# The attention's residual added by VectorE, layer-norm roots begun by ScalarE, and another order of work

## The chip, the cores and the metric

The program runs on all 8 cores of one Trainium2 chip, each core with one sequence of 256 tokens of width 128; the cores do the same work and exchange nothing. The metric is the device time of the slowest core, in microseconds (us): 614.37 us, the median of three runs (613.84 to 614.5). Each core has TensorE (PE in the profile; its weight loads are PEld), VectorE (DVE), ScalarE (ACT), GpSimd (POOL) and a queue for transfers (SP).

## The reference, cut to what matters

All in float32. A linear attention and a residual come first, then a stack F1 of six layers, one sliding-window attention B with gates, and a stack F2 with the six layers again. Each layer of a stack is an attention with windows of 32 tokens and then a feed-forward:

```python
def l2norm(t):
    return t / jnp.maximum(jnp.linalg.norm(t, axis=-1, keepdims=True), 1e-12)

def attn_layer(x, Wqkv, qs, ksc, Wo):
    q, k, v = (sh(t) for t in jnp.split(x @ Wqkv, 3, -1))   # 16 heads of 64
    q = l2norm(q) * qs                                       # one root per token and head
    k = l2norm(k) * ksc
    ...                                                      # rotation by position, both scaled
    out = local_attention(q, k, v)
    return out @ Wo

def ffn_layer(x, g, bln, W1, b1, W2, b2):
    mu = x.mean(-1, keepdims=True)
    var = ((x - mu) ** 2).mean(-1, keepdims=True)
    xn = (x - mu) / jnp.sqrt(var + 1e-05) * g + bln          # one root per token
    a, gate = jnp.split(xn @ W1 + b1, 2, -1)
    return a * jax.nn.gelu(gate, approximate=False) @ W2 + b2
```

In a layer the sum of x and its attention goes into the feed-forward, and the sum of that and the feed-forward is the next x. Half of the channels is shifted by one token ahead of each part, which the kernel does by writing 64 of the 128 channels one column further on.

## The kernel before, in words

**Units.** The 256 tokens are two tiles of 128. A unit is one tile of one attention layer: 13 attention layers (6 of F1, B, 6 of F2) make 26 units, 24 of them with a feed-forward. Unit n needs the input that unit n-2 (same tile, layer before) leaves, and keys and values of the neighbouring tile. So two units are always in flight: while unit n projects, rotates and scores, unit n-1 (called m) weights its values, projects out, normalises and runs its feed-forward.

**Order.** Each engine runs one list of steps written out by hand, once for every turn of `for step in STEPS`; a step whose unit does not exist in that turn is left out. All synchronisation is by semaphores. An engine does nothing behind an instruction that waits. A turn of steady state lasts some 21 us.

**One unit along its path.** `project_qk(n, 0..3)` on PE makes k (0, 1) and q (2, 3) in banks pj0 and pj1, in turn; ACT squares them (`take_squares`), DVE adds the squares by head (`sum_squares`) and multiplies by the tables of the rotation (`turn`), POOL adds the two parts (`turn_add`). `qk_root(n, g, i)`, with g = 0 for k and 1 for q, is the inverse root of 16 sums per token in nine small steps i = 0..8 on DVE, each behind the one before it by a semaphore. `turn_norm` on POOL multiplies by the root. `transpose_qk(n, 0..3)` on PE turns the four quarters into tp0 and tp1, and `drain_qk(n, 0..3)` on ACT copies them out; `project_v(n, 0..1)` makes v; `scores_mask` writes the mask into sc0 or sc1, and `scores` adds the scores. `scores(n, 0)` waits for the first three drains. Then `scores_max`, `scores_less_max` (DVE), `exps` (ACT), `weight_sums`, `invert_sums` (DVE), `normalise` (POOL), `transpose_weights` (DVE), `place_own` (POOL) and `place_before` (ACT). In the turn after it: `values(m, 0..1)` (PE), `outputs(m, 0..1)` (ACT copies PSUM to oT), `out_proj(m, 0..1)` (PE).

**The residual and the layer norm (the part that the change touches).** `out_proj(m, 0)` begins with `add_to_y`: two float32 products with the identity (L383), each on 64 channels, write x into the bank of the sum, and the eight products of the output projection (L541) add to it. `set_mid` on ACT (L767) copies the bank, in two halves, into x_mid. `mid_centre` (L370) takes the mean off; `mid_squares` (ACT, L677) squares; `mid_var` (L376, L378) makes the variance; `mid_root(m, 0..5)` are six small steps on DVE of one column each (L846, L903, L849, L903, L908, L855): a guess from the bits of the number, a Newton step and a cubic step. `mid_spread` (L388) spreads the root over the bank, `mid_keep`, `ffn_scale` (L1056) and `ffn_offset` (L1063) on DVE make xn. Then `ffn_hidden(m, 1)` (gate half) and `(m, 0)` (L555) on PE, `gelu` on ACT (L785), `ffn_gated` on DVE (L1070), `ffn_out` on PE (L567) and `set_next` on ACT (L778), which writes the input of unit m+2.

**Where things stand in the orders.** PE: `out_proj`, then transposes 0 and 1, `mid_centre`, mask 1, `project_v(n, 0)`, `mid_var`, mask 0, transpose 2, `project_v(n, 1)`, `mid_spread`, scores 0, `ffn_hidden(m, 1)`, transpose 3, `ffn_hidden(m, 0)`, scores 1, `ffn_out`. ACT: `outputs(m, 1)`, `set_mid`, drain 0, `mid_squares`, drains 1 and 2, `take_v(n, 0)`, gelu 0, drain 3, gelu 1 and 2, `exps(n, 0)`, `set_next`. DVE: root of k, `sum_squares(n, 3)`, `turn(n, 2)`, root of q, `turn(n, 3)`, `mid_root`, `mid_keep`, `ffn_scale`, `ffn_offset`, `scores_max(n, 0)`. ScalarE holds one set of function tables at a time, and Gelu and Exp are in different sets: two loads in each turn, placed by the compiler.

Of the kernel before, what the change touches and what calls it, by code (L numbers as in the profile page):

```python
# [10 lines left out]
ALU = mybir.AluOpType  # L11
# [16 lines left out]
RSQRT_MAGIC = float(0x5F3759DF)  # L28
HCH = [(0, 128), (128, 128), (256, HID - 256)]
# [43 lines left out]
NORM_AT = {name: k for k, name in enumerate(NORMS)}  # L73

# [10 lines left out]
ROOT_BY = -256.0 / 3.0  # L85
NEWTON_LESS, CUBIC_LESS, CUBIC_MORE = 3.0, 40.0 / 3.0, 80.0
# [5 lines left out]
QUARTIC = (-5.145508540303612, 10.804835347675473, -11.99754891588518, 8.987042049548803)  # L92
LN_STEPS, QK_STEPS = 6, 9
# [27 lines left out]
def layout(parts):  # L121
# [11 lines left out]
    ("a_wq", A_H), ("a_wk", A_H), ("a_wv", A_H), ("a_wo", D), ("ones", 128), ("tri", T + 128),  # L133
# [7 lines left out]
def build(nc):  # L141
# [10 lines left out]
    with ctx:  # L152
# [21 lines left out]
        a_wo, ones, tri = late_at("a_wo", A_H), late_at("ones", A_H), late_at("tri")  # L174
        mask = late_at("mask")
# [26 lines left out]
        rn_u = sb("rn_u", [128, 2 * H])  # L202
# [24 lines left out]
        rstd = sb("rstd", [128, 1])  # L227
# [31 lines left out]
        rn_x, rn_g, rn_t = ([a[:, H * i:H * (i + 1)] for a in (tp[0], sc[0])] for i in range(3))  # L259
# [26 lines left out]
        clamped = sem("clamped")  # L286
# [75 lines left out]
        def _(pe):  # L362
# [22 lines left out]
            def norm_spread(name):  # L385

                pe.wait_ge(rstd_steps, LN_STEPS * (NORM_AT[name] + 1))
                pe.matmul(pv_spread, rstd[:, 0:1].to_broadcast([128, 128]), spreader, start=True,  # L388
                          stop=True).then_inc(spread_done, 1)
# [253 lines left out]
            for step in STEPS:  # L643
                project_qk(step - 2, 1)
                project_qk(step - 2, 2)
                values(step - 3, 0)
                project_qk(step - 2, 3)
                values(step - 3, 1)
                out_proj(step - 3, 0)
# [731 lines left out]
```

## Time and profile before

| | |
|---|---|
| median of three runs | 614.37 us |
| profiled execution, slowest core: span from its first to its last instruction | 613.2 us |
| spans of the eight cores in it | 611.2 to 613.2 us |
| granted clock, mean of each core | 0.992 to 0.997 |
| busy: PE, DVE, ACT, POOL | 537.0, 477.4, 433.9, 368.8 us |

The profile gives no time of its own for that execution beyond the span. A busy share is read with care: PE's matrix products are shown with modelled ends that overlap. The order in time matters more: in the timeline each row has a start, the time until the last of its instructions ends, the engine, the line, out<-in, and in square brackets how long the engine was idle and what ended it. A float32 product is shown as two instructions (x2), and times within a row overlap.

### The profile page before, as it was taken

Reading aid. Unit: us, or ns where it says so; the run is one execution under the profiler, and the core shown is the slowest. Engines: PE = TensorE matmul, PEld = TensorE weight load, DVE = VectorE, ACT = ScalarE, POOL = GpSimd, SP = SyncE. Lnnn points to the kernel's source line nnn. Section 1 sums busy time; section 2 is a strip of 40 time slices with the busy share of each in tenths; the row PEclk is TensorE's granted clock in tenths of the full one; section 3 lists DMA queues with packets and bytes.
Section 4 is the critical chain, followed back from the end, with each engine's and each line's share of the span. In section 5 each row is a group of like instructions: output and inputs, shape, how many; then the busy total and the mean of one; then the engine's idle time right before and its main releaser. Section 6 shows DMA issues by size and latency. Waiting matters only on the chain.

```text
span 613.2 us, 14464 instructions; the slowest of 8 cores (611.2 to 613.2 us)
## 1 busy us (share of the span) xinstructions
PE 537.0 (88%) x5113; PEld 355.9 (58%) x5122; DVE 477.4 (78%) x1262; ACT 433.9 (71%) x850; POOL 368.8 (60%) x471
## 2 busy tenths in 40 slices
PE   8777899889889988988987888988898899889886
PEld 4335575557556755755743645755665566557554
DVE  2578889888988888896346788898889888888962
ACT  1136877787787778776855558778777877787772
POOL 6258558656855865683032665685577559557750
PEclk9898999999999999999999989999999999999999
DMA  8601022031021120210301310130320221100000
GB/s 251 219 1 69 2 83 92 3 105 69 17 91 69 71 86 20 71 70 2 105 25 46 106 67 3 71 106 1 106 71 2 105 71 70 37 2 2 1 7 4
DMA packets 6407, 36.78 MB, mean 60 GB/s; under 512 B 704, under 2 KB 1216, under 8 KB 2880
## 3 DMA queue, kind: packets, MB, share of 16 engines
q1 hardware_dynamic: 6336, 35.86, 17.0%
q8 instruction: 41, 0.67, 0.5%
q14 instruction: 30, 0.25, 0.1%
HBM read 35.73 MB, written 0.13 MB: 58 GB/s over the span
## 4 chain that ended last, share of the span: by engine, by line
PE 48%; POOL 14%; DVE 14%; ACT 13%; issue 8%; POOLq 0%; ACTq 0%; DVEq 0%
PE tp L460 7%; PE pj L445 7%; POOL dense L1237 7%; PE sc L486 5%; PE pj L432 5%; PE mm L541 5%; POOL rot L1250 4%; ACT L736 4%; ACT pr L736 4%; PE mm L555 3%; DVE sums L1020 3%; DVE turned L997 3%; PE pv L518 2%; POOL rot L1259 2%; DVE prT L1042 2%
## 5 line engine op out<-in xcount | busy, mean ns | idle before, releaser
L1224 POOL TENSOR_TENSOR pr<-pr,rs 128x512 f32<-128x512 f32 x52 | 54.1, 1042 | 186.7 <-DVE rs L1034 186.7
L432 PE MATMUL pj<-attn_w,x_in 128*128 128x512 f32 x192 | 107.9, 650 | 47.4 <-DVE turned L997 27.1
L1250 POOL TENSOR_TENSOR rot<-turned 128x512 f32<-128x512 f32 x96 | 121.1, 1272 | 14.7 <-DVE turned L997 11.6
L997 DVE TENSOR_TENSOR turned<-pj,tabs 128x1024 f32<-128x1024 f32 x96 | 116.3, 1211 | 5.1 <-ACT sq L705 3.6
L1259 POOL TENSOR_TENSOR rot<-rot,rn 128x512 f32<-128x512 f32 x96 | 99.0, 1042 | 10.9 <-DVE rn L858 8.1
L1237 POOL COPY dense<-prT 32x256 f32<-32x256 f32 x208 | 81.8, 393 | 10.6 <-DVE prT L1042 1.0
L432 PEld LDWEIGHTS pj<-attn_w,x_in 128*128 128x128 f32 x192 | 29.5, 192 | 95.9 <-DVE turned L997 50.9
L705 ACT ACTIVATE sq<-pj 128x512 f32<-128x512 f32 x96 | 57.4, 598 | 26.2 <-PE pj L432 25.0
L748 ACT ACTIVATE dense<-prT 32x256 f32<-32x256 f32 x156 | 64.7, 415 | 6.4 <-DVE prT L1042 4.5
L728 ACT ACTIVATE kT<-tp 64x512 f32<-64x512 f32 x104 | 61.3, 589 | 7.4 <-PE tp L460 6.2
L460 PE MATMUL tp<-early_sb,rot 128*128 128x128 f32 x416 | 61.9, 276 | 4.9 <-POOL rot L1259 4.9
L953 DVE TENSOR_REDUCE ssq<-sq 128x8 f32<-128x512 f32 x96 | 64.0, 667 | 0.3 <-ACT sq L705 0.3
L486 PE MATMUL sc<-kT,qT 128*32 128x128 f32 (+1 forms) x1664 | 56.2, 269 | 2.7 <-ACT qT L724 2.1
L1006 DVE TENSOR_REDUCE mx<-sc 128x8 f32<-128x512 f32 x52 | 36.0, 692 | 24.4 <-PE sc L486 24.4
L460 PEld LDWEIGHTS tp<-early_sb,rot 128*128 128x128 f32 x416 | 46.5, 140 | 13.8 <-POOL rot L1259 12.3
L541 PE MATMUL mm<-oT,attn_w 128*128 128x128 f32 x416 | 53.3, 281 | 0.0
L541 PEld LDWEIGHTS mm<-oT,attn_w 128*128 128x128 f32 x416 | 48.4, 191 | 4.3 <-issue 4.3
L486 PEld LDWEIGHTS sc<-kT,qT 128*32 128x32 f32 x1664 | 42.2, 109 | 13.7 <-ACT qT L724 10.9
L445 PE MATMUL pj<-attn_w,x_in 128*128 128x512 f32 x96 | 49.1, 592 | 0.0
L767 ACT ACTIVATE x_mid<-mm 64x128 f32<-64x128 f32 x48 | 13.1, 273 | 41.9 <-PE mm L541 41.3
L724 ACT ACTIVATE qT<-tp 128x512 f32<-128x512 f32 x52 | 31.1, 597 | 14.9 <-PE tp L460 12.5
L1020 DVE TENSOR_REDUCE sums<-pr 128x8 f32<-128x512 f32 x52 | 35.3, 678 | 7.4 <-ACT pr L736 7.3
(158 smaller groups left out, 971.9 us busy)
## 6 DMA issues: line engine op xcount, KB each, us to landing
attn_w<-attn_w SPq DMA_DIRECT2D x26, 1024.0 KB, 6.0
ffn_w<-ffn_w SPq DMA_DIRECT2D x12, 533.0 KB, 3.8
late_sb<-late SPq DMA_DIRECT2D x1, 1131.5 KB, 9.1
late_sb<-late SPq DMA_DIRECT2D x1, 416.0 KB, 6.2
early_sb<-early SPq DMA_DIRECT2D x1, 193.0 KB, 3.1
early_sb<-early SPq DMA_DIRECT2D x1, 128.0 KB, 2.8
out<-out_sb SPq DMA_DIRECT2D x2, 64.0 KB, 1.6
```

Of the source, the lines that this page charges most:

```text
L432: pe.matmul(pj[j % 2][:, :], x, w_qk(layer)[:, j * 512:(j + 1) * 512], start=True, stop=True).then_inc(pj_filled, 1)
L445: pe.matmul(pj[j % 2][:, :], x, w_v(layer)[:, j * 512:(j + 1) * 512], start=True, stop=True).then_inc(pj_filled, 1)
L460: last = pe.transpose(tp[j % 2][:, i * 128:(i + 1) * 128], rot[:, c:c + 128], ident)
L486: last = pe.matmul(out[w * WIN:(w + 1) * WIN, :, CTX - (k1 - k0):], qT[:, c, w * WIN:(w + 1) * WIN], kT[:, c, :, k0:k1], start=False, stop ...
L541: last = pe.matmul(mm_y, w_o(layer)[:, c, :], oT[:, c, :], start=(c == 0 and not is_ffn(m)), stop=(c == HP - 1), skip_group_check=True)
L728: last = act.activation(kT[r, c:c + 4, e, t * 128:(t + 1) * 128], src[r], ACT.Copy)
L748: last = act.activation(dense[up, hs, r], prT[r, hs, 0:WIN], ACT.Copy)
L953: dve.tensor_reduce(ssq[:, j * 8:(j + 1) * 8], by_head(sq[:, j * 512:(j + 1) * 512]), AX_X, ALU.add).then_inc(summed, 1)
L997: dve.tensor_tensor(turned[:, j, :, :].rearrange("p k (h c) -> p k h c", c=DH), by_head(pj[j % 2][:, :]).unsqueeze(1).to_broadcast([128, 2 ...
L1237: last = pool.tensor_copy(dense[r, hs, r], prT[r, hs, WIN:CTX])
L1250: pool.tensor_tensor(dst, by_cos, by_sin[:, :, ::-1, :], ALU.add).then_inc(added, 1)
L1259: pool.tensor_tensor(q, q, rn[:, j * HALF:(j + 1) * HALF].unsqueeze(2).to_broadcast([128, HALF, DH]), ALU.mult).then_inc(rot_done, 1)
```

## The change

The two products with the identity are gone from `out_proj`; DVE adds x as it takes the sum out of PSUM (`set_mid` moves from ACT to DVE, between steps 2 and 3 of q's root). The layer norm's root begins on ACT as exp(-0.5 ln(var)), and DVE does one Newton step in place of six instructions. The root of q and k keeps nine instructions, but its polynomial is now a product of two quadratics, so that steps 3 and 4 and steps 5 and 6 don't need each other. Tables are loaded by instructions that the kernel names; Ln and Exp share a set. Orders: PE has `project_v(n, 0)` ahead of `mid_centre` and transpose 1, both masks behind `mid_var`, and `mid_spread` ahead of `project_v(n, 1)`. ACT has `take_squares(n, 2)` ahead of `place_before(m, 1)`, `take_squares(n, 3)` ahead of `outputs(m, 0)`, and `mid_log` and `mid_guess` ahead of drain 1. DVE has `sum_squares(n, 2)` ahead of the root of k. Most of the lines of the three lists that differ are the same cycle begun at another point. 64 KB more of constants are read at the start.

```diff
-LN_STEPS, QK_STEPS = 6, 9
+LN_STEPS, ROOT_STEPS, QK_STEPS = 2, 6, 9
 def out_proj(m, b):
-                    if is_ffn(m):
-                        add_to_y(x_in, m % TILES)
                 for c in range(4 * b, 4 * b + 4):
-                    last = pe.matmul(mm_y, w_o(layer)[:, c, :], oT[:, c, :], start=(c == 0 and not is_ffn(m)),
+                    last = pe.matmul(mm_y, w_o(layer)[:, c, :], oT[:, c, :], start=(c == 0),
 # PE
-                out_proj(step - 3, 1)
-                transpose_qk(step - 2, 0)
-                transpose_qk(step - 2, 1)
-                mid_centre(step - 3)
-                scores_mask(step - 2, 1)
-                project_v(step - 2, 0)
-                mid_var(step - 3)
-                scores_mask(step - 2, 0)
-                transpose_qk(step - 2, 2)
-                project_v(step - 2, 1)
-                mid_spread(step - 3)
-                scores(step - 2, 0)
+                out_proj(step - 1, 1)
+                transpose_qk(step, 0)
+                project_v(step, 0)
+                mid_centre(step - 1)
+                transpose_qk(step, 1)
+                mid_var(step - 1)
+                scores_mask(step, 0)
+                scores_mask(step, 1)
+                transpose_qk(step, 2)
+                mid_spread(step - 1)
+                project_v(step, 1)
+                scores(step, 0)
 # ACT
-            def set_mid(m):
-                f = ffn_unit(m)
-                act.wait_ge(wo_done, m + 1)
-                for dst, y in zip(halves(x_mid, m % TILES), both(mm_y)):
-                    act.activation(dst, y, ACT.Copy).then_inc(mid_set, 1)
+            def gelu_tables(m):
+                act.preload_act_table_set(GELU_SET)
+            def exp_tables(m):
+                act.preload_act_table_set(EXP_SET)
+            def mid_log(m):
+                act.wait_ge(var_done, NORM_AT[("ffn", m)] + 1)
+                act.activation(log_var[:, :], pv_var, ACT.Ln, scale=LOG_ROOT_BY ** -2).then_inc(log_set, 1)
+            def mid_guess(m):
+                act.wait_ge(log_set, ffn_unit(m) + 1)
+                wait(act, spread_done, NORM_AT[("ffn", m)])
+                act.activation(rstd[:, :], log_var[:, :], ACT.Exp, scale=-0.5).then_inc(root_guessed, 1)
-                place_before(step - 2, 1)
-                take_squares(step - 1, 2)
-                outputs(step - 2, 0)
-                take_squares(step - 1, 3)
-                outputs(step - 2, 1)
-                set_mid(step - 2)
-                drain_qk(step - 1, 0)
-                mid_squares(step - 2)
-                drain_qk(step - 1, 1)
+                take_squares(step, 2)
+                place_before(step - 1, 1)
+                take_squares(step, 3)
+                outputs(step - 1, 0)
+                outputs(step - 1, 1)
+                drain_qk(step, 0)
+                mid_squares(step - 1)
+                mid_log(step - 1)
+                mid_guess(step - 1)
+                drain_qk(step, 1)
 # DVE
+                u, w = x, gg
+                (b0, c0), (b1, c1) = QUADRATICS
-                dve.wait_ge(steps, QK_STEPS * r + i)
+                dve.wait_ge(steps, QK_STEPS * r + (0, 1, 2, 3, 3, 5, 5, 6, 8)[i])
                 elif i == 3:
+                    dve.tensor_tensor(tt, gg, y, ALU.mult).then_inc(steps, 1)
+                elif i == 4:
                     dve.tensor_tensor(t, gg, y, ALU.mult).then_inc(steps, 1)
-                elif i == 4:
-                    dve.tensor_scalar(u, t, QUARTIC[0], None, ALU.add).then_inc(steps, 1)
                 elif i == 5:
-                    dve.tensor_tensor(u, u, t, ALU.mult).then_inc(steps, 1)
-                elif i < 8:
-                    horner(u, QUARTIC[i - 5], t, (u, gg)[i - 6]).then_inc(steps, 1)
+                    add_mul(tt, b0, t, u).then_inc(steps, 1)
+                elif i == 6:
+                    add_mul(tt, b1, t, w).then_inc(steps, 1)
+                elif i == 7:
+                    add_mul(u, c0, y, v).then_inc(steps, 1)
                 else:
-                    horner(gg, QUARTIC[3], y, y).then_inc(steps, 1)
+                    add_mul(w, c1, v, y).then_inc(steps, 1)
+            def set_mid(m):
+                f = ffn_unit(m)
+                dve.wait_ge(wo_done, m + 1)
+                for dst, y, x in zip(halves(x_mid, m % TILES), both(mm_y), halves(x_in, m % TILES)):
+                    dve.tensor_tensor(dst, y, x, ALU.add).then_inc(mid_set, 1)
             def mid_root(m, i):
-                norm_root_step(("ffn", m), i)
+                if i == 0:
+                    dve.wait_ge(root_guessed, ffn_unit(m) + 1)
+                    dve.scalar_tensor_tensor(out=pv_nvt, in0=rstd[:, :], scalar=rstd[:, 0:1], in1=pv_var,
+                                             op0=ALU.mult, op1=ALU.mult).then_inc(rstd_steps, 1)
+                else:
+                    dve.wait_ge(rstd_steps, STEPS_TO[NORM_AT[("ffn", m)]] + 1)
+                    dve.scalar_tensor_tensor(out=rstd[:, :], in0=pv_nvt, scalar=3.0 * LOG_ROOT_BY ** 2, in1=rstd[:, :],
+                                             op0=ALU.subtract, op1=ALU.mult).then_inc(rstd_steps, 1)
                 sum_squares(step, 1)
+                sum_squares(step, 2)
                 qk_root(step, 0, 0)
                 qk_root(step, 0, 1)
                 qk_root(step, 0, 2)
-                sum_squares(step, 2)
...
                 qk_root(step, 1, 2)
+                set_mid(step - 1)
                 qk_root(step, 1, 3)
...
                 mid_root(step - 1, 0)
                 mid_root(step - 1, 1)
-                mid_root(step - 1, 2)
-                mid_root(step - 1, 3)
-                mid_root(step - 1, 4)
-                mid_root(step - 1, 5)
```

## Rows read from the trace of the kernel before

**Rows 1.** The page's first and fourth parts: busy time, and the chain's shares.

```profile
PE 537.0 (88%) x5113; PEld 355.9 (58%) x5122; DVE 477.4 (78%) x1262; ACT 433.9 (71%) x850; POOL 368.8 (60%) x471
PE 48%; POOL 14%; DVE 14%; ACT 13%; issue 8%; POOLq 0%; ACTq 0%; DVEq 0%
```

**Rows 2.** The chain of waits, part of an even turn: start us, us, what.

```profile
228.20 1.05 POOL rot L1259
...
232.40 0.86 PE pj L445 x2
233.26 0.24 PE pv L388 x2
233.50 1.01 PE sc L486 x32
234.51 0.86 PE mm L555 x6
...
236.96 1.28 ACT L736
```

**Rows 3.** Timeline: `ffn_scale` in eleven following turns, first and last.

```profile
62.90 0.36 DVE L1056 SCALAR_TENSOR_TENSOR pv<-cen,late_sb,pv 128x128 f32<-128x128 f32 x1 [0.38 <-PE pv L388]
...
276.18 0.36 DVE L1056 SCALAR_TENSOR_TENSOR pv<-cen,late_sb,pv 128x128 f32<-128x128 f32 x1 [0.38 <-PE pv L388]
```

**Rows 4.** Timeline of an odd turn: k's root, and two steps that don't need each other.

```profile
203.84 0.18 DVE L977 TENSOR_TENSOR tp<-tp,rn 128x16 f32<-128x16 f32 x1
203.93 0.67 DVE L953 TENSOR_REDUCE ssq<-sq 128x8 f32<-128x512 f32 x1
...
205.14 0.17 DVE L858 SCALAR_TENSOR_TENSOR rn_u<-rn_u,tp 128x16 f32<-128x16 f32 x1
205.35 0.18 DVE L858 SCALAR_TENSOR_TENSOR tp<-rn_u,tp 128x16 f32<-128x16 f32 x1
```

**Rows 5.** Groups by line and shape: xcount | busy us, mean ns | idle before.

```profile
L1080 DVE TENSOR_TENSOR early_sb<-early_sb,x_in 64x128 f32<-64x128 f32 x4 | 1.1, 286 | 0.1
L791 ACT ACTIVATE ge<-gz 128x16 f32<-128x16 f32 x2 | 0.4, 216 | 0.0
L785 ACT ACTIVATE gate<-mm,late_sb 128x128 f32<-128x128 f32 x48 | 17.4, 365 | 17.9 <-PE mm L555 17.9
```

**Rows 6.** Timeline of the odd turn of rows 4, from the output projection on.

```profile
205.47 0.44 PE L383 MATMUL mm<-x_in,early_sb 64*64 64x128 f32 x4
205.83 2.05 PE L541 MATMUL mm<-oT,attn_w 128*128 128x128 f32 x16
207.38 0.17 DVE L969 TENSOR_SCALAR sc<-ssq 128x16 f32<-128x16 f32 x1
209.37 1.04 POOL L1259 TENSOR_TENSOR rot<-rot,rn 128x512 f32<-128x512 f32 x1 [0.21 <-DVE rn L858]
213.29 0.70 PEld L555 LDWEIGHTS mm<-xn,ffn_w 128*128 128x128 f32 x6 [0.20 <-issue]
```

**Rows 7.** Timeline of the even turn after it (that of rows 2).

```profile
228.66 0.57 ACT L767 ACTIVATE x_mid<-mm 64x128 f32<-64x128 f32 x2 [1.74 <-PE mm L541]
229.21 1.27 POOL L1250 TENSOR_TENSOR rot<-turned 128x512 f32<-128x512 f32 x1
230.47 0.28 ACT L677 ACTIVATE csq<-mm 128x128 f32<-128x128 f32 x1
230.64 1.18 ACT L728 ACTIVATE kT<-tp 64x512 f32<-64x512 f32 x2
230.65 1.04 POOL L1259 TENSOR_TENSOR rot<-rot,rn 128x512 f32<-128x512 f32 x1 [0.17 <-DVE rn L858]
232.44 0.60 ACT L724 ACTIVATE qT<-tp 128x512 f32<-128x512 f32 x1 [0.61 <-PE tp L460]
```

**Rows 8.** Timeline of the last unit: its root and its spread.

```profile
603.78 0.16 DVE L846 TENSOR_SCALAR rstd<-pv 128x1 int32<-128x1 int32 x1 [9.36 <-PE pv L378]
...
605.16 0.49 PE L388 MATMUL pv<-early_sb,rstd 128*128 128x128 f32 x2 [0.32 <-DVE rstd L855]
```

More of the change, by code:

```diff
@@ L255, in build @@
         mm = bank("mm")
-        rn_x, rn_g, rn_t = ([a[:, H * i:H * (i + 1)] for a in (tp[0], sc[0])] for i in range(3))
+        rn_x, rn_g, rn_p = ([a[:, H * i:H * (i + 1)] for a in (tp[0], sc[0])] for i in range(3))
         mm_y, mm_gates = mm[:, 384:512], mm[:, 0:H]
@@ L643, in _ @@
             for step in STEPS:
[L644 to L649, printed above, removed]
-                out_proj(step - 3, 1)
-                transpose_qk(step - 2, 0)
-                transpose_qk(step - 2, 1)
-                mid_centre(step - 3)
-                scores_mask(step - 2, 1)
-                project_v(step - 2, 0)
-                mid_var(step - 3)
-                scores_mask(step - 2, 0)
-                transpose_qk(step - 2, 2)
-                project_v(step - 2, 1)
-                mid_spread(step - 3)
-                scores(step - 2, 0)
-                ffn_hidden(step - 3, 1)
-                transpose_qk(step - 2, 3)
-                ffn_hidden(step - 3, 0)
-                scores(step - 2, 1)
-                ffn_out(step - 3)
-                between_stacks(step - 3, 0)
-                between_stacks(step - 3, 1)
-                between_stacks(step - 3, 2)
-                between_stacks(step - 3, 3)
-                project_qk(step - 1, 0)
+                project_qk(step, 0)
+                project_qk(step, 1)
+                between_stacks(step - 2, 3)
+                project_qk(step, 2)
+                values(step - 1, 0)
+                project_qk(step, 3)
+                values(step - 1, 1)
+                out_proj(step - 1, 0)
+                out_proj(step - 1, 1)
[10 more added lines that the diff above has]
+                scores(step, 0)
+                ffn_hidden(step - 1, 1)
+                transpose_qk(step, 3)
+                ffn_hidden(step - 1, 0)
+                scores(step, 1)
+                ffn_out(step - 1)
+                between_stacks(step - 1, 0)
+                between_stacks(step - 1, 1)
+                between_stacks(step - 1, 2)
         @block.scalar
@@ L912, in norm_root @@
             def norm_root(name):
-                for i in range(LN_STEPS):
+                for i in range(ROOT_STEPS):
                     norm_root_step(name, i)
@@ L1147, in _ @@
             for step in STEPS:
+                mid_keep(step - 2)
+                ffn_scale(step - 2)
+                ffn_offset(step - 2)
+                scores_max(step - 1, 0)
+                scores_less_max(step - 1, 0)
+                between_stacks(step - 3, 5)
                 ffn_gated(step - 2, 0)
@@ L1272, in _ @@
             for step in STEPS:
-                normalise(step - 2, 1)
-                place_own(step - 2, 0)
-                place_own(step - 2, 1)
-                turn_add(step - 1, 0)
-                turn_add(step - 1, 1)
-                turn_norm(step - 1, 0)
-                turn_norm(step - 1, 1)
-                turn_add(step - 1, 2)
-                turn_norm(step - 1, 2)
-                turn_add(step - 1, 3)
-                turn_norm(step - 1, 3)
-                normalise(step - 1, 0)
+                place_own(step - 1, 0)
+                place_own(step - 1, 1)
+                turn_add(step, 0)
+                turn_add(step, 1)
+                turn_norm(step, 0)
+                turn_norm(step, 1)
+                turn_add(step, 2)
+                turn_norm(step, 2)
+                turn_add(step, 3)
+                turn_norm(step, 3)
+                normalise(step, 0)
+                normalise(step, 1)
 def constants():
```

81 lines of the change are left out of this document (44 added, 37 removed).

## The prediction

> **What bounds the kernel now.** First the page: PE is busy for 537 of 613.2 us and the chain that ended last is on PE for 48%, on POOL, DVE and ACT for some 14% each [rows 1]. So no engine bounds it alone; the order does. The reader then looks at a following pair of turns. The ten intervals between starts of `ffn_scale` from 62.90 to 276.18 us [rows 3] give 21.33 us a turn; I call a turn odd where the older unit is the second tile, with `cross` pieces to place. What is saved in one turn is saved about 21 times: these ten, and eleven in the second stack.
>
> The chain of waits of an even turn [rows 2] says which work counts between the output projection and the next `exps`: POOL's `turn_norm`, PE's v projection (0.86), spread (0.24), scores 0 (1.01), the gate half of the feed-forward (0.86), a transpose, then ACT: the drain, the gelus and a table load of 1.28 us that nothing covers. `mid_root` on DVE is not in it, and neither is `set_mid` on ACT. The timeline shows what releases PE in that stretch: transpose 2 waits for `turn_norm(n, 2)`, which ends at 231.69, and this stood idle for 0.17 us for q's root on DVE [rows 7]; in the odd turn it stood idle for 0.21 [rows 6]. A second small wait lies before the gate product: `xn` comes late, and the weight load had 0.20 us without work [rows 6]. So I expect little from work taken off and something from those two waits.
>
> **The change, part by part.**
>
> *Roots of q and k.* Steps that need each other start 0.21 us apart (205.14 and 205.35), steps that don't, 0.09 to 0.10 (203.84 and 203.93) [rows 4]. Now eight gaps of 0.21 make 1.68, with the last step's 0.17 1.85 us. After: i = 4 does not wait for 3, nor 6 for 5, and 7 needs only 5. The starts are 0, 0.21, 0.42, 0.63, 0.73, 0.94, 1.04, 1.15, 1.36: 0.32 less for each root. Bounds: 0 if the pairs start 0.21 apart after all, 0.35 at best. I take 0.30, the row of two independent steps being the same kind of operand (output in PSUM, then another instruction). `sum_squares(n, 2)` ran in the middle of k's root and now runs before it; its square comes from ACT earlier by the new order, so it costs the same and k's root ends 0.3 earlier.
>
> The Trainium skill speaks against this term: "VectorE: DVE Perf Modes", Terms, calls DRAIN a pipeline flush after every op, the next op issuing only when the pipe is empty. By that rule pairs would gain nothing and q's root would become later, the rival below; the trace has a reduction starting 0.09 us after a step of 0.18 us [rows 4], which I follow.
>
> *set_mid on DVE.* Two halves of 64x128 at 286 ns [rows 5], 0.60 us with the gap, inside q's root. In the odd turn the root's start moves from 207.38 [rows 6] to 207.08, its third step starts at 207.50, and the sum, which without the two identity products (0.36 us, 205.47 to 205.83, [rows 6]) is done by about 207.55, lets set_mid run from 207.60 to 208.20. The other six steps start at 208.14 and end at 209.04, where they end at 209.22 now (the wait of 0.15 after it is POOL's). Of k's 0.30, q's 0.30 and the 0.60 of set_mid plus its overlap, about 0.15 to 0.2 is left. No stall is added as long as PE's sum is there by DVE's arrival; in the even turn DVE arrives later than PE ends, too. Behind the waiting DVE stand q's root and `turn(n, 3)`, and for these wait POOL and PE.
>
> *POOL and PE.* `turn_norm(n, 2)` can then start when `turn_add(n, 2)` ends: 229.21 + 1.27 = 230.48, so about 230.52 in place of 230.65 [rows 7], 0.13 less; in the odd turn 0.2 less than 209.37. From there PE does the same three pieces in another order (0.57 + 0.86 + 0.24 us, [rows 2]), so scores 0 begins 0.13 (even) and 0.2 (odd) earlier. The exchange of spread and v projection by itself gains nothing before scores 0, but lets the spread run 0.86 us earlier, so `xn` is ready and the wait before the gate product goes: 0.20 of the weight loads, of which I count 0.13, the gap between the products. Bounds 0 and 0.20. The identity products save PE 0.36 us a turn in the projection; as PE waits for POOL two steps on, I cost this at nothing (bounds 0 and 0.36), and it buys the time that set_mid's later start on the slower path would need. `outputs(m, 0)` now stands behind the fourth square and ends later, but `outputs(m, 1)` follows it directly now as then and waits for PE's values, so the end of the sum is not later: nothing.
>
> *The layer norm's root.* DVE loses six steps (603.78 to just ahead of the spread at 605.16, [rows 8]) and gains two, which I put at 0.42 with the gap (0.17 to 0.2 each as the small steps of rows 4). ACT gains two of one column. The nearest rows are 216 ns for 16 columns and 365 ns for 128 columns with a bias [rows 5]; the trace has none of one column. I take 0.20 each, 0.50 with two gaps of 0.05, and keep 0.8 as the upper end. All this lies beside PE's work in a steady turn, if ACT is in time: it no longer waits for the sum (1.74 us idle, [rows 7]), so drain 0 runs 0.3 to 0.6 us earlier, the squares (behind drain 0, and behind `mid_centre`, which comes after one transpose and one v projection from `turn_norm`'s end at 228.2, about 229.8, [rows 2]) at about 230.10 in place of 230.47 [rows 7], the variance is there at 230.8, log and exp end at 231.3, drain 1 (1.18 us, [rows 7]) at 232.45, and drain 2 begins at 232.4, where it begins now at 232.44 [rows 7] because PE is not ready. Scores 0 needs it at 233.3, it ends at 233.0: 0.3 us of cover. Table loads stay at two a turn, behind the same instructions: no change. The Gelu load then ends at 234.8, the gate product at 235.0.
>
> *Start.* 64 KB more in a transfer of the start, and the other orders around attention B without a mechanism that I can price: nothing, within 1 us either way.
>
> **Sum.** Even 0.13 + 0.13 = 0.26, odd 0.20 + 0.13 = 0.33, mean 0.295; times 21 is 6.2 us. Units at the start of each stack have DVE's roots on the path with nothing beside them (two roots at 0.30 each, three such places): counting half of these, 0.9. In the last unit nothing stands beside the identity products (0.36) and the root: from 603.78 to the spread at 605.16 is 1.38 now, and 0.50 + 0.42 + 0.1 = 1.02 after, 0.36 less [rows 8]; together 0.7. In all 7.8 us of the profiled span of 613.2, which lies 1.2 under the median: 614.4 - 7.8 = 606.6 us.
>
> **Rivals.**
>
> *Slower: the pairs don't overlap, and set_mid sits in q's root.* Then k's root gains nothing, q's begins as now and ends 1.85 + 0.60 - 0.1 = 2.35 us later, 0.45 behind now; `turn_norm(n, 2)` is later by that, and after 0.13 from the gate 0.3 a turn is lost: 21 of them, 6.3 us, less 0.7 at the end: 620. It decides at a saving of 0.44 us over both roots: below, q's root is later than now. For it: the new second operands differ in place from those of the pair seen. Against it: rows 4. Chance 0.10.
>
> *ACT becomes the bound.* Drains 1 and 2 stand behind log and exp. If these and the variance come 0.56 us later than I think (0.3 of cover, 0.26 of gain), the gain is gone; two activations at 365 ns take only the cover and leave the whole gain. With a late variance as well, half the gain stays: 610.5, still faster. Chance 0.12.
>
> *The PE work taken off counts in full.* In the odd turn the chain runs through PE from the values to the gate, and the 0.36 lies on it. If POOL's stretches shorten too, a turn gives 0.5: 10.5 + 1.6 = 12 us, 602. Against it POOL's back-to-back chain in the even turn [rows 7]. Chance 0.16.
>
> *Nothing moves*, as another step of the loop (the table load, `exps`, sums, `place_own`) takes up the slack by waiting for something older: 614. Against it, all of those follow the gelu by dependence. Chance 0.05.
>
> **How the numbers follow.** My case has 0.57 (603.5 to 609.5 us). The range of 601 to 612 takes in the ACT and PE cases and leaves out the slower one and most of no change. About 0.2% (1.2 us) is what can be told from nothing here: faster 0.82, same 0.06, slower 0.12.
>
> **What would show it.** Each step right: in both roots starts 0.1 apart at steps 4, 6 and 8; set_mid directly behind the third step with no wait for PE; `turn_norm(n, 2)` with under 0.05 us of idle time for DVE; the gate product's weight load without its gap; turns of 21.0 us. It would be wrong if POOL's idle time before that step grew, if ACT stood in front of scores 0 with drain 2 ending behind 233.3 in the even turn's phase, or if DVE waited for PE's sum.

## The result

The changed kernel takes 612.12 us (median of four, 611.97 to 612.67) against 614.43 us before: a ratio of 0.9956, 95% interval 0.9944 to 0.9967, so 2 to 3.4 us faster. Forecast were 606.6 us, 7.8 less, and a range that ended at 612: the direction was right, the size a third of what was said. The profiled execution's span is 610.2 us in place of 613.2.

Page of the changed kernel, parts 1 and 4 (they answer to [rows 1]):

```profile
PE 528.9 (87%) x5026; PEld 347.3 (57%) x5026; DVE 462.2 (76%) x1214; ACT 431.5 (71%) x851; POOL 368.2 (60%) x471
PE 39%; DVE 25%; ACT 15%; issue 12%; POOL 7%; ACTq 0%; POOLq 0%; DVEq 0%
```

PE lost 8 us of work and DVE 15, which is more than the gain; and the chain now passes DVE for 25% in place of 14%, POOL for 7% in place of 14%.

Where the 3.0 us of the spans came from is read from the starts of `exps(n, 0)` in both timelines. I call the time from one to the next a turn. Up to the second stack's steady part they are:

| stretch | before | after | less |
|---|---|---|---|
| first turn with a feed-forward in it (44 to 68 us) | 23.56 | 22.59 | 0.97 |
| steady turns, odd / even | 21.52 / 21.14 | 21.48 / 21.12 | 0.04 / 0.02 |
| attention B and around it, four turns (281 to 376 us) | 95.13 | 93.89 | 1.24 |
| last `exps(n, 0)` to the end | 23.85 | 23.04 | 0.81 |

The steady turns, on which 6.2 us of the forecast rested (it counted 21 of them), are 20 between these starts. They gave some 0.6 us, which two single turns at other lengths (21.72 and 21.47 us in the changed kernel's profile) take away again: the steady turns of both stacks together last 426.65 us, 426.60 before. The gain is at the edges.

The timeline of an odd turn of the changed kernel (start us, us, engine, line, out<-in, idle before it) shows why; it answers to [rows 4] and [rows 6]:

```profile
203.63 0.18 DVE L998 TENSOR_TENSOR tp<-tp,rn 128x16 f32<-128x16 f32 x1
203.72 0.16 DVE L1000 TENSOR_TENSOR rn_t<-tp,rn 128x16 f32<-128x16 f32 x1
204.34 0.17 DVE L875 SCALAR_TENSOR_TENSOR rn<-tp,rn_v 128x16 f32<-128x16 f32 x1
...
206.16 0.17 DVE L988 TENSOR_SCALAR sc<-ssq 128x16 f32<-128x16 f32 x1
206.57 0.18 DVE L996 TENSOR_TENSOR sc<-sc,rn 128x16 f32<-128x16 f32 x1
206.74 0.61 DVE L1079 TENSOR_TENSOR x_mid<-mm,x_in 64x128 f32<-64x128 f32 x2
207.38 0.18 DVE L998 TENSOR_TENSOR sc<-sc,rn 128x16 f32<-128x16 f32 x1
207.60 0.17 DVE L1000 TENSOR_TENSOR rn_t<-sc,rn 128x16 f32<-128x16 f32 x1
208.24 0.17 DVE L875 SCALAR_TENSOR_TENSOR rn<-sc,rn_v 128x16 f32<-128x16 f32 x1
208.55 1.04 POOL L1295 TENSOR_TENSOR rot<-rot,rn 128x512 f32<-128x512 f32 x1 [0.49 <-DVE rn L875]
209.15 0.17 ACT L808 ACTIVATE log_var<-pv 128x1 f32<-128x1 f32 x1 [0.47 <-PE pv L384]
209.35 0.20 ACT L814 ACTIVATE rstd<-log_var 128x1 f32<-128x1 f32 x1
...
209.85 0.16 DVE L1164 SCALAR_TENSOR_TENSOR rstd<-pv,rstd 128x1 f32<-128x1 f32 x1
210.06 0.30 PEld L394 LDWEIGHTS pv<-late_sb,rstd 128*128 128x128 f32 x2
210.67 0.60 ACT L728 ACTIVATE qT<-tp 128x512 f32<-128x512 f32 x1
210.98 0.35 DVE L1094 TENSOR_SCALAR xn<-pv,late_sb 128x128 f32<-128x128 f32 x1
211.34 0.81 PEld L492 LDWEIGHTS sc<-kT,qT 128*32 128x32 f32 x32 [0.76 <-ACT qT L728]
212.35 0.71 PEld L559 LDWEIGHTS mm<-xn,ffn_w 128*128 128x128 f32 x6 [0.20 <-issue]
```

k's root does what was said: its fourth and fifth steps (L998, L1000) start 0.09 us apart. q's root has set_mid inside. It starts 0.17 behind the third step instead of 0.09, as it waits for PE's sum; and behind it L998 and L1000 start 0.22 apart, not 0.09. The root ends 13.71 us behind its turn's `exps` (208.41 - 194.70), where it ended 13.62 behind before: not 0.2 earlier but 0.09 later. POOL's idle time before `turn_norm(n, 2)` grew from 0.21 [rows 6] to 0.49 us. In the even turn the root ends 13.37 us behind `exps`, to 0.01 as before. The last row shows the second miss: the gate product's weight load has its 0.20 us without work as in [rows 6], though the norm's last step (L1094) had ended 1.02 us earlier. That was never a wait for `xn`.

The rows between show what stands next in line. The weight load of the spread (L394) starts 0.05 us behind the end of the layer norm's root (210.01), and the weight load of scores 0 (L492) 0.07 us behind the end of drain 2 (211.27).

The chain of waits of the same turn (start us, us, what) puts the place in one view; it answers to [rows 2]:

```profile
207.06 0.30 DVE x_mid L1079
...
208.56 1.05 POOL rot L1295
...
209.65 0.66 PE tp L466 x4
```

PE was 0.36 us a turn lighter, and in exchange its path runs through DVE. In the even turn PE now stands idle for nearly as long, until `turn_norm(n, 2)` ends:

```profile
230.79 0.66 PE L466 MATMUL tp<-early_sb,rot 128*128 128x128 f32 x4 [0.33 <-POOL rot L1295]
```

### The profile page after: what moved, and what is told of

Same layout as the page of the kernel before. It is cut to its first block, busy times and chain, and to the rows that moved or that the text cites. A ratio compares the mean times of both kernels' runs of the same rounds, so it can differ in the third digit from the quotient of the medians.

```text
span 610.2 us, 14234 instructions; the slowest of 8 cores (608.4 to 610.2 us)
## 1 busy us (share of the span) xinstructions
PE 528.9 (87%) x5026; PEld 347.3 (57%) x5026; DVE 462.2 (76%) x1214; ACT 431.5 (71%) x851; POOL 368.2 (60%) x471
## 4 chain that ended last, share of the span: by engine, by line
PE 39%; DVE 25%; ACT 15%; issue 12%; POOL 7%; ACTq 0%; POOLq 0%; DVEq 0%
PE sc L492 5%; PE tp L466 5%; PE pj L438 5%; PE mm L545 5%; POOL rot L1295 4%; ACT L799 4%; DVE turned L1018 4%; ACT pr L740 4%; PE pj L451 4%; PE mm L559 3%; DVE sums L1041 3%; DVE ssq L970 3%; PE pv L524 2%; PE sc L524 2%; DVE prT L1063 2%
## 5 line engine op out<-in xcount | busy, mean ns | idle before, releaser
L438 PE MATMUL pj<-attn_w,x_in 128*128 128x512 f32 x192 | 105.9, 639 | 49.4 <-DVE turned L1018 28.4
L466 PE MATMUL tp<-early_sb,rot 128*128 128x128 f32 x416 | 64.1, 276 | 6.1 <-POOL rot L1295 5.2
L970 DVE TENSOR_REDUCE ssq<-sq 128x8 f32<-128x512 f32 x96 | 62.1, 668 | 0.0
L492 PE MATMUL sc<-kT,qT 128*32 128x128 f32 (+1 forms) x1664 | 56.2, 269 | 2.8 <-ACT qT L728 2.2
L492 PEld LDWEIGHTS sc<-kT,qT 128*32 128x32 f32 x1664 | 42.2, 109 | 28.4 <-ACT qT L728 28.4
L451 PE MATMUL pj<-attn_w,x_in 128*128 128x512 f32 x96 | 49.2, 594 | 0.0
L1034 DVE TENSOR_TENSOR sc<-sc,mx 128x512 f32<-128x512 f32 x52 | 36.4, 699 | 1.8
L1063 DVE STREAM_TRANSPOSE prT<-pr 128x512 f32<-128x512 f32 x52 | 36.3, 699 | 1.3 <-POOL pr L1260 1.0
```

The costliest lines, as they stand in the source:

```text
L438: pe.matmul(pj[j % 2][:, :], x, w_qk(layer)[:, j * 512:(j + 1) * 512], start=True, stop=True).then_inc(pj_filled, 1)
L451: pe.matmul(pj[j % 2][:, :], x, w_v(layer)[:, j * 512:(j + 1) * 512], start=True, stop=True).then_inc(pj_filled, 1)
L466: last = pe.transpose(tp[j % 2][:, i * 128:(i + 1) * 128], rot[:, c:c + 128], ident)
L492: last = pe.matmul(out[w * WIN:(w + 1) * WIN, :, CTX - (k1 - k0):], qT[:, c, w * WIN:(w + 1) * WIN], kT[:, c, :, k0:k1], start=False, stop ...
L970: dve.tensor_reduce(ssq[:, j * 8:(j + 1) * 8], by_head(sq[:, j * 512:(j + 1) * 512]), AX_X, ALU.add).then_inc(summed, 1)
```

## The experiments

Turn lengths are those of `exps(n, 0)` in each profile (steady part, odd / even). Times are against the kernel before in the same call.

| run | us | ratio, 95% interval | turn odd / even |
|---|---|---|---|
| before | 614.4 to 615.2 | | 21.52 / 21.14 |
| changed | 612.1 | 0.9956 (0.9944 to 0.9967) | 21.48 / 21.12 |
| e1 old roots of q, k | 623.6 | 1.0148 (1.0129 to 1.0167) | 21.88 / 21.64 |
| e2 new roots alone | 612.6 | 0.9962 (0.9947 to 0.9977) | 21.52 / 21.15 |
| e3 set_mid behind q's root | 621.9 | 1.0112 (1.0094 to 1.0130) | 21.87 / 21.63 |
| e4 residual back on PE and ACT | 620.8 | 1.0097 (1.0080 to 1.0113) | 21.98 / 21.40 |
| e5 residual alone, old order | 623.6 | 1.0131 (1.0114 to 1.0148) | 21.87 / 21.63 |
| e6 old layer-norm root | 630.5 | 1.0243 (1.0228 to 1.0258) | 22.26 / 21.92 |
| e7 transpose 3 ahead of the gate | 609.2 | 0.9904 (0.9890 to 0.9919) | 21.37 / 20.97 |
| e8 e2 with that exchange | 634.0 | 1.0295 (1.0275 to 1.0316) | 22.40 / 22.04 |
| e9 e8 with named table loads | 609.4 | 0.9914 (0.9900 to 0.9929) | 21.38 / 21.01 |
| e10 e7, set_mid one pair later | 608.3 | 0.9894 (0.9879 to 0.9908) | 21.33 / 20.94 |
| e11 e7, log behind the drains | 635.5 | 1.0338 (1.0321 to 1.0356) | 22.53 / 22.20 |
| e12 e11, set_mid behind q's root | 630.5 | 1.0256 (1.0241 to 1.0271) | 22.12 / 22.12 |

**e1, the old roots in the changed kernel.**

```diff
-                    add_mul(tt, b0, t, u).then_inc(steps, 1)
+                    dve.tensor_tensor(u, u, t, ALU.mult).then_inc(steps, 1)
...
```

> The changed kernel with the old polynomial in the roots of q and k (eight dependent gaps), all else as changed. Theory: the end of q's root on DVE starts turn_norm(n, 2), and with it every turn. k's root ends 0.31 us later, q's 0.2 more, so turn_norm(n, 2) starts 0.5 later behind exps, and a turn is 0.4 to 0.5 longer: 612.1 + 21 x 0.45 + 1.5 = 623 us, slower than before the change. Rival (PE or ACT sets the turn, the root has cover): within 1 us of 612.

623.6 us, turns 0.40 and 0.52 longer. The rival falls: in the new order a longer root of q has no cover. Its last step starts 0.42 us (odd) and 0.53 us (even) later behind `exps`, and nearly all of it is in the turn. That a shorter one would give as much back does not follow, and e10 speaks against it.

**e2, the new roots in the kernel before.**

```diff
-                    horner(u, QUARTIC[i - 5], t, (u, gg)[i - 6]).then_inc(steps, 1)
+                    add_mul(tt, b0, t, u).then_inc(steps, 1)
...
```

> The kernel before with the product of two quadratics in the roots of q and k, nothing else. Theory: q's root has no set_mid in it, so all its pairs start 0.09 apart, it lasts 1.51 instead of 1.85, and POOL does not wait for it; even turns gain 0.12 us, odd ones, where PE arrives at transpose 2 at the same time, under 0.1; with some 1 to 2 us at the starts of the stacks: 610 to 611 us, as good as the whole change or better. Rival (the change's gain comes from the residual or the layer norm): 613.5 to 614.5.

612.6 us, which lies between the two expectations; its interval and the whole change's overlap nearly wholly. So the roots alone are enough for the gain. But the steady turns didn't move at all (21.52 and 21.15), though POOL's wait went, as its row in the timeline of e2 shows:

```profile
207.94 1.04 POOL L1263 TENSOR_TENSOR rot<-rot,rn 128x512 f32<-128x512 f32 x1
209.42 0.60 PE L460 MATMUL tp<-early_sb,rot 128*128 128x128 f32 x4
```

In this odd turn `turn_norm(n, 2)` ends at 208.98 and transpose 2 starts 0.44 later, 14.93 us behind `exps` (209.42 - 194.49), where it was 14.92 before: PE had other pieces ahead of it, and POOL's old wait lay beside PE's queue. The even turn has another reason. Its rows before and in e2:

```profile
232.24 1.02 PE L445 MATMUL pj<-attn_w,x_in 128*128 128x512 f32 x2
232.80 0.16 DVE L855 SCALAR_TENSOR_TENSOR rstd<-pv,rstd 128x1 f32<-128x1 f32 x1
233.01 0.30 PEld L388 LDWEIGHTS pv<-early_sb,rstd 128*128 128x128 f32 x2 [0.58 <-DVE rstd L855]
```

```profile
231.04 1.02 PE L445 MATMUL pj<-attn_w,x_in 128*128 128x512 f32 x2
231.71 0.16 DVE L855 SCALAR_TENSOR_TENSOR rstd<-pv,rstd 128x1 f32<-128x1 f32 x1
231.92 0.30 PEld L388 LDWEIGHTS pv<-early_sb,rstd 128*128 128x128 f32 x2 [0.68 <-DVE rstd L855]
```

The v projection (L445) does come 0.09 us earlier, 15.03 us behind `exps` (231.04 - 216.01) in place of 15.12 (232.24 - 217.12). But the weight load of the spread waits for the last step of the layer norm's root, which ends 15.86 us behind `exps`, 15.84 before, and starts 0.05 us after it in both. So with POOL's wait gone the layer norm's root holds the even turn. No run puts log and exp into the old order, so what a shorter one would give there is not shown.

The gain of e2 is in its first turn (22.37 in place of 23.56, so 1.19 less) and around attention B (93.37 in place of 95.13, so 1.76 less). I take it that few pieces lie beside the roots there; this is not shown. Both are more than the whole change has there (0.97 and 1.24). The time from the last `exps(n, 0)` to the end is 23.83, as good as before, so the 0.81 us of the tail come from other parts of the change.

**e3, set_mid behind q's root.**

```diff
-                set_mid(step - 1)
                 qk_root(step, 1, 3)
...
                 qk_root(step, 1, 8)
+                set_mid(step - 1)
```

> The changed kernel with set_mid behind the last step of q's root instead of behind the third. Theory that the root alone sets the turn: turn_norm(n, 2) starts 0.1 (even) to 0.5 us (odd) earlier, 606 to 607 us. Theory that ACT's queue is next: set_mid ends 0.9 later, the squares, the log and with them drains 1 and 2 too, scores 0 waits for drain 2 and a turn is 0.5 to 0.8 longer: 623 to 628. In both: tt and t start 0.09 apart and the root lasts 1.51 us.

621.9 us: slower as the second theory said, though by less (turns 0.39 and 0.51 longer; 0.5 to 0.8 and 623 to 628 us were expected). In the odd turn `turn_norm(n, 2)` starts 13.44 us behind `exps` in place of 13.85, and the root lasts 1.51 us, as expected. But the timeline of e3 has the rest:

```profile
197.59 0.60 ACT L740 ACTIVATE pr<-sc 128x512 f32<-128x512 f32 x1
...
210.48 0.70 DVE L1079 TENSOR_TENSOR x_mid<-mm,x_in 64x128 f32<-64x128 f32 x2
...
212.54 0.17 ACT L808 ACTIVATE log_var<-pv 128x1 f32<-128x1 f32 x1 [0.50 <-PE pv L384]
212.85 1.18 ACT L732 ACTIVATE kT<-tp 64x512 f32<-64x512 f32 x2
213.44 0.30 PEld L394 LDWEIGHTS pv<-late_sb,rstd 128*128 128x128 f32 x2 [0.29 <-DVE rstd L1164]
214.05 0.60 ACT L728 ACTIVATE qT<-tp 128x512 f32<-128x512 f32 x1
214.72 1.08 PE L492 MATMUL sc<-kT,qT 128*32 128x64 f32 x32
```

set_mid is late, so the log is, and two things stand behind the log: drains 1 and 2 on ACT, and the layer norm's root, for which the spread waits ahead of the v projection. Scores 0 starts 17.13 us behind `exps`, 16.64 in the changed kernel. The chain of waits of e3 runs through log, exp, root, spread and v projection to scores 0, without a gap on PE behind the spread; drain 2 ends (214.65) at about the same time. So the expectation had the log right and named the wrong wait behind it, or only one of two.

**e4, the residual back on PE, the copy on ACT, in the changed kernel.**

```diff
+                    if is_ffn(m):
+                        add_to_y(x_in, m % TILES)
...
+                set_mid(step - 1)
                 drain_qk(step, 0)
                 mid_squares(step - 1)
```

> The changed kernel with the residual back on PE (two identity products) and set_mid back on ACT, ahead of drain 0. Theory that DVE's set_mid holds the turn: turn_norm(n, 2) starts 0.1 to 0.4 us earlier and 607 to 610 us. Theory that ACT's queue is next: the copy (0.57) and the later sum (0.36) push drain 0, the log, the exp and drains 1 and 2, and scores 0 starts 0.4 later: about 620.

620.8 us, as the second theory said: `turn_norm(n, 2)` starts 0.41 us earlier behind `exps` in the odd turn (13.44), and yet odd turns are 0.50 longer and even ones 0.28. The way is that of e3: the chain of waits goes from PE's sum through the copy, drain 0, the squares, log, exp and root to the spread, whose weight load at 214.25 has 0.30 us of idle time that the root's last step ended.

**e5, the residual alone in the old order.**

```diff
-                    if is_ffn(m):
-                        add_to_y(x_in, m % TILES)
...
+                set_mid(step - 1)
                 qk_root(step, 1, 3)
```

> The kernel before with one part of the change: DVE adds x in set_mid, between the third and fourth step of q's root, and the identity products are gone; orders, both roots and the layer norm as before. Theory (q's root starts POOL's turn_norm(n, 2), and set_mid inside costs 0.5 to 0.6 us): transpose 2 comes 0.4 us later, a turn is 0.4 longer, 621 to 624 us. Rival (PE sets these turns, as the chain of waits of before shows, so its 0.36 us less counts): odd turns shorter, 609 to 612.

623.6 us, turns 0.35 and 0.49 longer. The rival falls: 0.36 us less on PE counts for nothing when its transpose comes later through DVE and POOL. In the odd turn POOL stands idle for 0.72 us until the root is there, and PE waits for `turn_norm(n, 2)` at transpose 2, which it did not do before:

```profile
214.23 0.66 PE L460 MATMUL tp<-early_sb,rot 128*128 128x128 f32 x4 [0.30 <-POOL rot L1257]
```

The part costs about as much a turn in the old order as the new roots save in the new one (e1: 0.40 and 0.52).

**e6, the layer norm's root back on DVE.**

```diff
-                mid_log(step - 1)
-                mid_guess(step - 1)
...
                 mid_root(step - 1, 1)
+                mid_root(step - 1, 2)
...
+                mid_root(step - 1, 5)
```

> The changed kernel with the layer norm's root back on DVE in six steps, no log and exp on ACT; all else as changed. Theory: the new order puts the spread ahead of the v projection, so the root is now on the path: it ends at turn(n, 3)'s end + 1.3 us, 0.9 later than now, PE waits for it ahead of project_v(n, 1), and a turn is 0.6 to 0.8 longer: 625 to 629 us. Rival (the root has cover as before): 611 to 613, or better, as drain 1 no longer waits for log and exp.

630.5 us, turns 0.78 and 0.80 longer, at the upper end of what was expected a turn. PE waits for the root at the spread:

```profile
216.33 0.49 PE L394 MATMUL pv<-early_sb,rstd 128*128 128x128 f32 x2 [0.55 <-DVE rstd L870]
```

With the spread ahead of the v projection, log and exp are not optional. In the old order the six steps had the v projection beside them, and just enough of it: the spread followed them by 0.05 us (e2).

**e7, transpose 3 and drain 3 ahead, in the changed kernel.** The chain of [rows 2] goes on from the gate product to transpose 3, drain 3, the gelus and the table load.

```diff
-                ffn_hidden(step - 1, 1)
                 transpose_qk(step, 3)
+                ffn_hidden(step - 1, 1)
...
-                gelu(step - 2, 0)
                 drain_qk(step - 1, 3)
+                gelu(step - 2, 0)
```

> The changed kernel with transpose 3 ahead of the gate product on PE and drain 3 ahead of gelu 0 on ACT, nothing else. If the path runs gate product, transpose 3, drain 3, gelus 1 and 2, table load as the chain shows, then the gelus end 0.2 to 0.25 us earlier though the gate product comes 0.45 later, and a turn gains 0.2: 607 to 608 us. Rival (the Gelu table load or DVE's hid product is next): 611 to 613.

609.2 us, turns 0.11 and 0.15 shorter: two thirds of what I expected in a turn, short of the 607 to 608 us expected, and clear of the changed kernel's interval. Timeline of e7:

```profile
209.94 1.28 ACT L795 ACT_TABLE_LOAD   x1
210.52 0.42 PEld L466 LDWEIGHTS tp<-early_sb,rot 128*128 128x128 f32 x4 [0.20 <-issue]
211.24 0.60 ACT L728 ACTIVATE qT<-tp 128x512 f32<-128x512 f32 x1
211.89 0.87 ACT L779 ACTIVATE gate<-mm,late_sb 128x128 f32<-128x128 f32 x3
212.78 1.28 ACT L799 ACT_TABLE_LOAD   x1
```

The three gelus run in one piece, and the Exp load follows 0.02 us behind them. The Gelu load ends at 211.22, 0.02 ahead of drain 3: it is next in line. The 0.20 us without work now lie ahead of transpose 3, which has taken the place behind scores 0: they belong to that place and not to `xn`.

**e8, the same exchange in the kernel before with the new roots.**

```diff
-                ffn_hidden(step - 3, 1)
                 transpose_qk(step - 2, 3)
+                ffn_hidden(step - 3, 1)
...
-                gelu(step - 2, 0)
                 drain_qk(step - 1, 3)
+                gelu(step - 2, 0)
```

> The kernel before with the new roots of q and k and the same exchange of transpose 3 and drain 3. Expected as the run on the changed kernel: 0.2 us a turn less than the new roots alone (612.6): 608 us. Rival: 612 to 613.

634.0 us: both expectations missed. The timeline of e8 shows what I had not thought of:

```profile
218.63 0.60 ACT L724 ACTIVATE qT<-tp 128x512 f32<-128x512 f32 x1 [1.74 <-PE tp L460]
219.24 1.28 ACT L785 ACT_TABLE_LOAD   x1
220.54 0.87 ACT L785 ACTIVATE gate<-mm,late_sb 128x128 f32<-128x128 f32 x3
```

The compiler's Gelu load stands directly ahead of the first gelu, now behind drain 3, and ACT stood idle for 1.74 us ahead of drain 3, in which it could have been loaded. The Trainium skill says as much of its place ("ScalarE: Activation LUTs", Step-by-step: what each stage is for: the load comes right before the activation that needs it), and this row agrees. It also puts a drain of 1380 ns behind each load (What ACT_TABLE_LOAD costs); here the activation starts 0.02 us behind the load's end (219.24 + 1.28 to 220.54), so the trace does not agree and 1.28 us is the price.

**e9, e8 with the loads named, the Gelu load ahead of drain 3.**

```diff
+                gelu_tables(step - 2)
                 drain_qk(step - 1, 3)
                 gelu(step - 2, 0)
...
                 gelu(step - 3, 2)
+                exp_tables(step - 3)
                 exps(step - 2, 0)
```

> The kernel before with the new roots, the exchange of transpose 3 and drain 3, and table loads named as in the change, the Gelu load ahead of drain 3. Theory: the exchange without named loads was slow because the compiler put the Gelu load directly ahead of gelu 0, so behind drain 3's wait for PE, with 1.3 us in the open; named, a turn gains 0.2 over the new roots alone: 607 to 609 us. Rival (the exchange itself does not fit the old order): above 612.

609.4 us, 24.6 less than e8 in medians, just above the 607 to 609 expected; the rival falls. The edit names the Exp load too, but that follows the gelus by 0.02 us in both (221.41 and 221.43 in e8, 212.57 and 212.59 in e9), so what moved is the Gelu load. So 0.99 of the time before is reached without the residual on DVE, without log and exp and, but for the exchange, in the old order.

**e10, e7 with set_mid one pair later.**

```diff
-                set_mid(step - 1)
                 qk_root(step, 1, 3)
                 qk_root(step, 1, 4)
+                set_mid(step - 1)
                 qk_root(step, 1, 5)
```

> The exchange on the changed kernel (609.2 us), and set_mid one pair later, between steps 4 and 5 of q's root. Theory: the steps that follow set_mid directly start 0.21 apart, as the queue has not run ahead; if the pair tt, t is ahead of it, it overlaps, and DVE no longer waits 0.08 us for PE in the odd turn: q's root ends 0.1 to 0.2 us earlier, turns 0.1 shorter, 607 us. Rival: the pair u, w behind set_mid loses its overlap instead, or set_mid's 0.2 us later end pushes drain 1: 609 or more.

608.3 us, the fastest here, where 607 was expected; against e7 turns are 0.04 and 0.03 shorter (0.1 was expected), and the two intervals overlap, so what it has over e7 is read from the turns. Timeline of e10:

```profile
205.05 0.18 DVE L998 TENSOR_TENSOR sc<-sc,rn 128x16 f32<-128x16 f32 x1
205.14 0.16 DVE L1000 TENSOR_TENSOR rn_t<-sc,rn 128x16 f32<-128x16 f32 x1
205.22 0.60 DVE L1079 TENSOR_TENSOR x_mid<-mm,x_in 64x128 f32<-64x128 f32 x2
205.85 0.26 DVE L875 SCALAR_TENSOR_TENSOR sc<-sc,rn_t 128x16 f32<-128x16 f32 x2
206.15 0.17 DVE L875 SCALAR_TENSOR_TENSOR rn_v<-sc,rn 128x16 f32<-128x16 f32 x1
...
208.11 0.16 DVE L1164 SCALAR_TENSOR_TENSOR rstd<-pv,rstd 128x1 f32<-128x1 f32 x1
208.32 0.30 PEld L394 LDWEIGHTS pv<-late_sb,rstd 128*128 128x128 f32 x2
```

The pair L998, L1000 overlaps again (0.09) and set_mid does not wait. So does the pair of L875 directly behind set_mid (two of them in 0.26 us), against the theory of the expectation. The step after that pair is late: L875's rn_v starts 0.30 behind the first of it, 0.21 in the roots that have nothing inside. From start (204.42) to end (206.52) q's root with set_mid is 2.10 us here, 2.25 in the changed kernel's odd turn. Little of that reaches the turn: in the odd turn transpose 2 starts 0.19 us earlier behind `exps` than in e7 (14.94 and 15.13), but the spread's weight load only 0.05 (15.49 and 15.54), and it starts 0.05 behind the end of the layer norm's root (208.27). So the gain ends at the layer norm's root.

**e11 and e12, log and exp behind the drains.** PE has transpose 1 ahead of `mid_centre`, `mid_var` behind transpose 2 and the spread behind scores 0; e12 has set_mid behind q's root too.

```diff
-                mid_log(step - 1)
-                mid_guess(step - 1)
                 drain_qk(step, 1)
...
                 drain_qk(step - 1, 2)
+                mid_log(step - 2)
+                mid_guess(step - 2)
                 take_v(step - 1, 0)
```

> The exchange, and log and exp behind drains 1 and 2 on ACT, mid_var behind transpose 2, the spread behind scores 0, transpose 1 ahead of mid_centre on PE; set_mid stays inside q's root. Theory: scores 0 no longer waits for the spread (0.22) nor the drains for the log: scores 0 starts 0.2 to 0.3 earlier; if xn is there in time the turn gains that: 604 to 606 us. Rival (xn, now late, holds the gate product): 609 to 613.

> As the run before, and set_mid behind q's root. Theory: now turn_norm(n, 2) starts 0.1 to 0.5 earlier, ACT's drains no longer stand behind the log; what is late next is xn, some 0.9 later; hand walk: exps(n, 0) 0.3 to 0.4 us earlier in an odd turn than in the changed kernel: 603 to 606 us. Rival (the layer norm's chain is then the path): 612 or more.

Both missed, and far: 635.5 and 630.5 us, above the rivals' times too. Timeline of e11:

```profile
218.46 0.16 DVE L1164 SCALAR_TENSOR_TENSOR rstd<-pv,rstd 128x1 f32<-128x1 f32 x1
...
219.49 0.49 PE L394 MATMUL pv<-late_sb,rstd 128*128 128x128 f32 x2
220.01 0.35 DVE L1087 SCALAR_TENSOR_TENSOR pv<-cen,late_sb,pv 128x128 f32<-128x128 f32 x1 [1.20 <-PE pv L394]
...
220.90 0.90 PE L559 MATMUL mm<-xn,ffn_w 128*128 128x128 f32 x6 [0.49 <-DVE xn L1094]
```

The rival had the wait right and its price too low: the root is done at 218.62 but its spread stands behind scores 0 (218.48, 1.08 us), and the gate product waits for `xn`. Here the profile names DVE as what ended PE's idle time; where it said "issue" there was none of this.

## Why the prediction was wrong, step by step

The term that failed is the 6.2 us of the steady turns, 0.295 us a turn. It rested on three steps: that set_mid would leave the roots 0.15 to 0.2 us ahead, that POOL's wait for DVE sets the turn, and that the gap before the gate product is a wait for `xn`. None of the three held.

- *The pairs of the roots*: right. 0.32 us a root was expected; k's root lasts 1.51 us where it took 1.85, and q's as well where nothing is inside. What the Trainium skill says of DRAIN ("VectorE: DVE Perf Modes", Terms), which spoke against it, does not fit these pairs, 0.09 us apart with 0.18 us of work each.
- *set_mid inside q's root*: the first step that failed. "About 0.15 to 0.2 is left" left nothing. In the odd turn I let set_mid add 0.43 us to the root (207.50 to 208.14 for the step from the third to the fourth, instead of 0.21). It added 0.60 there (0.81 us from 206.57 to 207.38, with 0.08 of waiting for PE and no overlap behind it) and 0.13 in the pair that no longer overlapped: 0.73. q's root ends 0.09 later (odd) or as before (even). I had given this rival ("it decides at a saving of 0.44 us over both roots") 0.10, and with another cause, pairs that do not overlap in either root; that q's root would end later was right, for the odd turn, its price (0.45) too high.
- *POOL's wait ahead of turn_norm(n, 2) as what sets the turn*: the second step that failed. e2 took it away in the old order and no turn moved. In the odd turn PE came to transpose 2 no sooner; I had read the chain of waits, which runs through PE without a gap there, and then followed an idle time on another engine instead. In the even turn the spread waited for the layer norm's root, of which the prediction says that it is "not in it". In the new order too a saving would have met it soon: in the odd turn the root ends 0.05 us ahead of the spread, and of e10's 0.19 us at transpose 2 the spread kept 0.05.
- *The gap before the gate product*, 0.13 us a turn: the third step that failed. It is 0.20 us of the weight load's "issue" in either kernel, whether `xn` is 0.16 or 1.02 us early, and in e7 it lies ahead of transpose 3.
- *Identity products at nothing*: not shown by itself, as no run takes them away alone. Together with set_mid they do cost something: e5 shows that their removal with set_mid on DVE loses 0.35 to 0.49 us a turn in the old order, and e4 that undoing it loses 0.28 to 0.50 in the new one.
- *Log and exp beside PE's work*: the price was right (0.40 us for both with their gap, 0.50 was expected), and so was the cover of drain 2 in the even turn (0.30 us ahead of scores 0, 0.3 expected). In the odd turn there is next to none: drain 2 ends 0.07 us ahead of scores 0, and the profile names it as what ended the weight load's idle time. What was not seen is that the new order, with the spread ahead of the v projection, needs them (e6), and how near the path they lie (e3, e4).
- *Edges*: 0.9 us was expected at the starts and measured 0.97 in the first turn and 1.24 around attention B, 2.2 us together; less than half was expected. Tail: 0.7 expected, 0.81 measured. That 2.3 us were gained at all, and the direction was right, comes from these two smaller terms and not from the mechanism that carried the forecast; that the direction came out right is in that sense luck.

So the sum should have been nothing in the steady turns, 2 us at the starts and 0.8 at the end: 2.8 to 3 us of span, which is what the two spans differ by.

Not settled: why steps behind set_mid lose their overlap. It does not go with the place directly behind set_mid, as the pair in e10 overlaps there. In both orders the late step is the first behind set_mid that writes to SBUF (rn_t in the changed kernel, rn_v in e10; the steps between write to PSUM, `sc` in the rows), while set_mid's second half had written the upper 64 partitions of SBUF. That is a pattern in two orders and not a test: the 64 channels, the two instructions and the semaphore were not varied. Nor does a run split the 1.24 us around attention B by edits; e2 has 1.76 there, so the new roots are enough for it and something else in the change takes part of it back.

## What to carry to other kernels

An idle time of an engine is worth something only if the next engine on the path waits for it: look whether that engine has a gap at the same place, and best take the wait away alone, as e2 did, before counting it twenty times. Then look what waits next: here the spread had the layer norm's root only 0.05 us ahead of it. When work is moved off the busiest engine, count what it is put in front of: here 0.6 us in the middle of a root made the root 0.73 us longer and with the old roots a turn 0.35 to 0.49 us (e5), and in the place behind the root turns grew by 0.39 to 0.51 us by another way (e3). Where the compiler's place for a table load falls behind a wait, name the load by hand ahead of that wait; it was worth 25 us between e8 and e9.

## What was not expected of the hardware

- Two small VectorE steps that don't need each other start 0.09 us apart, but L998 and L1000 0.21 to 0.22 behind set_mid's pair (207.38 and 207.60), with the same instructions and the same waits. In e10 the pair directly behind set_mid overlaps.
- The two halves of set_mid, on 64 channels each and independent, start 0.30 to 0.32 us apart at 0.287 us each: no overlap at all.
- An activation of one column costs 0.17 (log) and 0.20 us (exp), nearly what 16 columns cost (0.216, [rows 5]).
